# A stack of four graph layers on one core: rounds of sixteen graphs in place of eight, one product for the mean rows of two graphs, other orders of the engines' programs

**Trace summary.** How to read it: one execution, slowest core, us unless ns; L and a number is a source line. 1 busy time by engine, 2 the same in 40 slices (tenths; PEclk the granted TensorE clock), 3 DMA queues, 4 the chain that set the end, 5 groups by cost and what they waited for, 6 DMA issues and landing times.

```text
span 310.1 us, 8197 instructions
## 1 busy us (share of the span) xinstructions
PE 287.2 (93%) x2314; PEld 263.1 (85%) x2314; DVE 270.9 (87%) x1355; ACT 262.0 (84%) x877; POOL 230.8 (74%) x363
## 2 busy tenths in 40 slices
PE   0699999999999999899999999899999999989991
PEld 0589887899979988799988988799997998879991
DVE  1679999979999999987999999987899999987776
ACT  1697898878999799887999789887899879987893
POOL 3877686699985778689986787679988587678910
PEclk9999999999999999999999999999999999999997
DMA  4925330000011850000011471000011100000003
GB/s 108 276 86 181 126 103 2 0 1 3 19 52 52 266 162 0 2 2 2 3 52 54 140 254 51 0 3 0 2 38 51 54 3 0 1 3 0 2 28 115
DMA packets 15983, 17.80 MB, mean 57 GB/s; under 512 B 2752, under 2 KB 11840, under 8 KB 15936
## 3 DMA queue, kind: packets, MB, share of 16 engines
q1 hardware_dynamic: 15936, 17.25, 18.1%
HBM read 13.05 MB, written 4.19 MB: 56 GB/s over the span
## 4 chain that ended last, share of the span: by engine, by line
PE 70%; ACT 22%; DVE 3%; issue 3%; SPq 1%; DMA 1%; ACTq 0%; DVEq 0%
PE bank L917 20%; PE bank L866 9%; PE bank L870 8%; PE bank L845 7%; PE bank L818 5%; PE bank L889 5%; PE bank L903 5%; ACT relu_y L513 4%; ACT expy L512 4%; ACT val L475 4%; ACT hT L444 3%; PE bank L914 3%; PE bank L877 2%; PE bank L872 2%; ACT edgesT L463 2%
## 5 line engine op out<-in xcount | busy, mean ns | idle before, releaser
L352 POOL TENSOR_TENSOR rs<-ve,minus_half 128x2 f32<-128x2 f32 x128 | 90.6, 709 | 54.7 <-DVE ve L584 53.8
L917 PE MATMUL bank<-val,pT 128*128 128x129 f32 x512 | 74.7, 275 | 0.0
L640 DVE SCALAR_TENSOR_TENSOR pT<-bank,val,edgesT 128x256 f32<-128x256 f32 x128 | 55.7, 477 | 14.2 <-PE bank L877 13.5
L917 PEld LDWEIGHTS bank<-val,pT 128*128 128x128 f32 x512 | 68.0, 193 | 0.0
L364 POOL TENSOR_TENSOR h<-h,rs 128x256 f32<-128x256 f32 x96 | 61.4, 640 | 5.0
L570 DVE BATCH_NORM_STATS2 st<-x 128x6 f32<-128x128 f32 x192 | 46.1, 281 | 0.5
L475 ACT ACTIVATE val<-bank,val 128x128 f32<-128x128 f32 x128 | 44.7, 444 | 0.0
L845 PE MATMUL bank<-w_gat,hT 128*128 128x131 f32 x256 | 41.7, 286 | 2.4 <-ACT hT L444 1.2
L358 POOL TENSOR_TENSOR h<-x,mv 128x256 f32<-128x256 f32 x64 | 39.5, 617 | 4.8
L845 PEld LDWEIGHTS bank<-w_gat,hT 128*128 128x128 f32 x256 | 34.3, 194 | 6.6 <-issue 4.2
L818 PE MATMUL bank<-ident,h 128*128 128x128 f32 x192 | 38.3, 282 | 0.2 <-DVE h L589 0.2
(11 more groups left out here) (78 smaller groups left out, 717.1 us busy)
## 6 DMA issues: line engine op xcount, KB each, us to landing
edges<-in_adj SPq DMA_DIRECT2D x32, 256.0 KB, 3.6
xin<-in_x SPq DMA_DIRECT2D x32, 128.0 KB, 2.6
out_x<-result SPq DMA_DIRECT2D x32, 128.0 KB, 1.7
w_rel<-in_L_gnn_weight SPq DMA_DIRECT2D x1, 256.0 KB, 4.6
w_gat<-in_L_gnn_W SPq DMA_DIRECT2D x2, 64.0 KB, 2.0
a_gat<-in_L_gnn_a SPq DMA_DIRECT2D x4, 0.5 KB, 2.1
a_rel<-in_L_gnn_a SPq DMA_DIRECT2D x4, 0.5 KB, 3.2
bias<-in_L_gnn_bias SPq DMA_DIRECT2D x1, 64.0 KB, 4.6
```

Source lines behind the costliest of these rows:

```text
L352: pool.tensor_tensor(rs[:, k], ve[:, k], minus_half[:, :], ALU.pow).then_inc(rs_ready, 1)
L640: last = dve.scalar_tensor_tensor(pT[:, n % 4, u], bank_z(n)[:, 0], val[:, k, u, D + 2:D + 3], edgesT[:, k, u], ALU.max, ALU.mult)
L917: last = pe.matmul(bank_o(n)[:, t], pT[:, n % 4, u, t * P:(t + 1) * P], values[:, u], start=(u == 0 and layer == 1), stop=(u == T - 1), sk ...
```

**Starting point.**

- time, median of 3 runs: 312.04 us (311.93 to 312.7)
- the profiled execution: 311.94 us, span 310.1 us
- busy: PE, PEld, DVE, ACT, POOL: 287.2, 263.1, 270.9, 262.0, 230.8 us
- PE in the chain of waits: 70% of the span (ACT 22%, DVE 3%)
- PE at L796 waiting for the load of a_gat, at the start: 5.7 us
- ACT at L468 waiting for PE at L847: 19.2 us in 32 waits
- one graph in layer 1, from one group of L917 products in the chain to the next: 2.63 us (114.40 to 117.03)
- one graph in layer 3, the same: 2.17 us (291.37 to 293.54)
- PE at 299.8 us: the end of the steady stream of products; 10 us of tail follow
- granted TensorE clock: full speed up to the last slice

**Task.**

```python
# x [32, 256, 128], adj [32, 256, 256] int32 (0 or 1)
for layer in (0, 1, 2, 3):
    h = maximum(layernorm(x), 0)
    if layer in (0, 3):            # graph attention
        Wh = h @ W
        e = leaky_relu((Wh @ a1)[:, :, None] + (Wh @ a2)[:, None, :], 0.2)
        out = softmax(where(adj > 0, e, -9e15)) @ Wh
        if layer == 3: out = elu(out)
    if layer == 1:                 # a relation for each edge type; with adj in (0, 1) only the first counts
        e = leaky_relu((h * a0) @ h.T, 0.2)
        out = softmax(where(adj == 1, e, -9e15)) @ h
    if layer == 2:                 # out = sum over relations r of (adj == r) @ h @ weight[r] + bias
        out = (adj == 1) @ h @ weight[0] + bias
    x = x + out
```

**Patch.**

- A round holds sixteen graphs (WIDE), so there are two rounds. What lives through several layers (x1, absent, edgesT, the statistics) has sixteen buffers, the loaded x (XS) and h (HS) twelve. The scratch tiles of the general version lie in those of the fast one.
- SyncE's loads and stores are a pipeline of their own, with lags; the first twelve loads of x run one ahead of those of the edges.
- The two mean rows of a pair of graphs come from one product of two columns (VB), by the second graph of the pair, and are copied once.
- The weights of layers 0 and 3 are loaded by ScalarE's queue, the two parts of `a` in one load; the four scalings of `a` come before the product, so that one product and one copy give all four extra columns. An exponential of one column is computed ahead.
- Semaphores z_put and z_taken are split by layer.
- The lags and the order of the stages are others on VectorE, ScalarE, GpSimd and TensorE.
- NORM_LIMIT, a bound in the flag, is 5 in place of 8.

```diff
-NORM_LIMIT = 8.0
+NORM_LIMIT = 5.0
...
 TINY = 2.0 ** -64
+VB = 2
 
 
 
 
 SLOTS = 8
+HS = 12
+XS = 12
+WIDE = 16
 ROUNDS = B // SLOTS
 
 ALL, ATTEND, GATS, NORMED, MULTI_REL, RGCN_REL = (0, 1, 2, 3), (0, 1, 3), (0, 3), (1, 2), (1,), (2,)
 NOT_LAST, FIRST, LAST = (0, 1, 2), (0,), (3,)
 
-ORDER = [(layer, rnd * SLOTS + k) for rnd in range(ROUNDS) for layer in range(4) for k in range(SLOTS)]
+ORDER = [(layer, first + k) for first in range(0, B, WIDE) for layer in range(4) for k in range(WIDE)]
 UNIT = {unit: n for n, unit in enumerate(ORDER)}
...
-        xin = sb("xin", [P, SLOTS, T, D])
-        x1 = sb("x1", [P, SLOTS, T, D])
+        xin = sb("xin", [P, XS, T, D])
+        x1 = sb("x1", [P, WIDE, T, D])
         edges = sb("edges", [P, SLOTS, T, N], i32)
-        absent = sb("absent", [P, SLOTS, T, N], bf16)
-
-        h = sb("h", [P, SLOTS, T, 1 + D])
+        absent = sb("absent", [P, WIDE, T, N], bf16)
...
-            for k in range(SLOTS):
+            def load_first(k):
+                sp.dma_start(edges[:, k].rearrange("p t n -> p (t n)"), adj_v[k]).then_inc(edges_loaded[k], 16)
+
+            for k in range(XS):
                 sp.dma_start(xin[:, k].rearrange("p t d -> p (t d)"), x_v[k]).then_inc(x_loaded[k], 16)
-                if k == 0:
-                    for i, (w, a) in enumerate(((w0, a0), (w3, a3))):
-                        sp.dma_start(w_gat[i][:, 0:D], w).then_inc(gat_loaded, 16)
-                        sp.dma_start(a_gat[i][:, 0:1], a[0:D, :]).then_inc(gat_loaded, 16)
-                        sp.dma_start(a_gat[i][:, 1:2], a[D:2 * D, :]).then_inc(gat_loaded, 16)
-                sp.dma_start(edges[:, k].rearrange("p t n -> p (t n)"), adj_v[k]).then_inc(edges_loaded[k], 16)
-                if k == 3:
-                    for r, m in enumerate((m0, m1, m2, m3)):
-                        sp.dma_start(a_rel[:, r:r + 1], m.rearrange("(p o) -> p o", o=1)).then_inc(loaded, 16)
+                if 1 <= k <= SLOTS:
+                    load_first(k - 1)
+            for r, m in enumerate((m0, m1, m2, m3)):
+                sp.dma_start(a_rel[:, r:r + 1], m.rearrange("(p o) -> p o", o=1)).then_inc(loaded, 16)
             sp.dma_start(w_rel[:, :, :], w2.rearrange("r i o -> i r o")).then_inc(loaded, 16)
             sp.dma_start(bias[:, :], b2.rearrange("(o d) -> o d", o=1).to_broadcast([P, D])).then_inc(loaded, 16)
 
...
+            def load_x(n, layer, g):
+                if g + XS < B:
+                    sp.wait_ge(o_taken, nth(NOT_LAST, n))
+                    sp.dma_start(xin[:, g % XS].rearrange("p t d -> p (t d)"), x_v[g + XS]).then_inc(x_loaded[g % XS], 16)
+
+            def load_edges(n, layer, g):
+                k = g % SLOTS
+                if g + SLOTS < B:
+                    sp.wait_ge(absent_ready, nth(FIRST, n))
+                    sp.dma_start(edges[:, k].rearrange("p t n -> p (t n)"), adj_v[g + SLOTS]).then_inc(edges_loaded[k], 16)
+
+            def store(n, layer, g):
+                k = g % SLOTS
+                sp.wait_ge(result_ready, nth(LAST, n))
                 sp.dma_start(out_v[g], result[:, k].rearrange("p t d -> p (t d)")).then_inc(stored[k], 16)
 
-            for rnd in range(ROUNDS):
-                if rnd + 1 < ROUNDS:
-                    for k in range(SLOTS):
-                        load((rnd + 1) * SLOTS + k)
-                for k in range(SLOTS):
-                    store(rnd * SLOTS + k)
+            pipeline([(load_x, SP_LAG, FIRST), (load_edges, SP_LAG, FIRST), (store, SP_LAG + 1, LAST)])
...
             def subtract_mean(n, layer, g):
                 k = g % SLOTS
 
                 pool.wait_ge(rs_ready, nth(ALL, n))
-                pool.tensor_tensor(h[:, k, :, 0:D], (xin if layer == 0 else x1)[:, k],
-                                   mv[:, k, :, 0:1].to_broadcast([P, T, D]), ALU.subtract).then_inc(less_mean, 1)
+                if n >= HS:
+                    pool.wait_ge(o_put, nth(ALL, n - HS))
+                pool.tensor_tensor(h[:, n % HS, :, 0:D], xin[:, g % XS] if layer == 0 else x1[:, g % WIDE],
+                                   mv[:, g % WIDE, :, 0:1].to_broadcast([P, T, D]), ALU.subtract).then_inc(less_mean, 1)
 
...
             def add_bias(n, layer, g):
                 k = g % SLOTS
                 pool.wait_ge(o_taken, nth(NOT_LAST, UNIT[1, g]))
-                pool.tensor_tensor(xb[:, k], x1[:, k],
+                if g % WIDE >= SLOTS:
+                    pool.wait_ge(o_taken, nth(NOT_LAST, n - SLOTS))
+                pool.tensor_tensor(xb[:, k], x1[:, g % WIDE],
                                    bias[:, :].rearrange("p (o d) -> p o d", o=1).to_broadcast([P, T, D]),
                                    ALU.add).then_inc(xb_ready, 1)
...
-            pipeline([(subtract_mean, 1, MULTI_REL), (subtract_mean, 1, FIRST),
-                      (inverse_deviation, 0, FIRST), (add_bias, 0, RGCN_REL),
-                      (scale_deviation, 1, MULTI_REL), (inverse_deviation, 0, RGCN_REL),
-                      (subtract_mean, 1, LAST), (scale_deviation, 1, FIRST),
-                      (inverse_deviation, 0, MULTI_REL), (scale_deviation, 1, LAST),
-                      (inverse_deviation, 0, LAST)])
+            pipeline([(inverse_deviation, 8, FIRST), (inverse_deviation, 8, LAST),
+                      (scale_deviation, 9, LAST), (inverse_deviation, 8, MULTI_REL),
+                      (scale_deviation, 9, FIRST), (subtract_mean, 8, FIRST),
+                      (inverse_deviation, 8, RGCN_REL), (subtract_mean, 8, LAST),
+                      (subtract_mean, 8, MULTI_REL), (scale_deviation, 9, MULTI_REL),
...
+            for i, (w, a) in enumerate(((w0, a0), (w3, a3))):
+                act.dma_start(w_gat[i][:, 0:D], w).then_inc(gat_loaded[i], 16)
+                act.dma_start(a_gat[i][:, :], a.rearrange("(c p) o -> p (c o)", c=2), allow_slow_non_contiguous=True).then_inc(gat_loaded[i], 16)
             act.wait_ge(ident_ready, 7)
-            act.wait_ge(wT_done, 2)
+            act.activation(junk[:, 0:1], ones[:, :], ACT.Exp)
             for i in range(2):
-                last = act.activation(w_gatT[i][:, :], ps_w[:, i * D:(i + 1) * D], ACT.Copy)
-            last.then_inc(wT_ready, 1)
-
-            act.wait_ge(wa_done, 2)
-            act.activation(norms[:, :], ps_w[:, 256:260], ACT.Square).then_inc(norms_ready, 1)
+                act.wait_ge(gat_loaded[i], GAT_WEIGHTS)
+                act.activation(a_four[i][:, 0:1], a_gat[i][:, 1:2], ACT.Copy)
+                act.activation(a_four[i][:, 1:2], a_gat[i][:, 0:1], ACT.Copy, scale=1 - SLOPE)
+                act.activation(a_four[i][:, 2:3], a_gat[i][:, 1:2], ACT.Copy, scale=SLOPE - 1)
+                act.activation(a_four[i][:, 3:4], a_gat[i][:, 1:2], ACT.Copy, scale=SLOPE).then_inc(a_scaled, 1)
+                act.wait_ge(wT_done, i + 1)
+                act.activation(w_gatT[i][:, :], ps_w[i][:, 0:D], ACT.Copy).then_inc(wT_ready, 1)
             for i in range(2):
-                act.activation(w_gat[i][:, D:D + 1], ps_w[:, 257 + 2 * i:258 + 2 * i], ACT.Copy)
-                act.activation(w_gat[i][:, D + 1:D + 2], ps_w[:, 256 + 2 * i:257 + 2 * i], ACT.Copy, scale=1 - SLOPE)
-                act.activation(w_gat[i][:, D + 2:D + 3], ps_w[:, 257 + 2 * i:258 + 2 * i], ACT.Copy, scale=SLOPE - 1)
-                last = act.activation(w_gat[i][:, D + 3:D + 4], ps_w[:, 257 + 2 * i:258 + 2 * i], ACT.Copy, scale=SLOPE)
-            last.then_inc(constants, 1)
+                act.wait_ge(wa_done, i + 1)
+                act.activation(w_gat[i][:, D:D + 4], ps_w[i][:, 256:260], ACT.Copy).then_inc(constants, 1)
+            for i in range(2):
+                last = act.activation(norms[:, 2 * i:2 * i + 2], ps_w[i][:, 256:258], ACT.Square)
+            last.then_inc(norms_ready, 1)
 
...
             def exponentials_of_s(n, layer, g):
                 k = g % SLOTS
                 act.wait_ge(v_put, nth(GATS, n))
                 act.activation(val[:, k, :, D:D + 3], bank_v(n)[:, :, D:D + 3], ACT.Exp).then_inc(exps_ready, 1)
-                act.activation(vsum[:, n % 4:n % 4 + 1], bank_vsum(n), ACT.Copy, scale=TINY)
+                if k % VB == VB - 1:
+                    act.activation(vsum[:, k - VB + 1:k + 1], bank_vsum(n), ACT.Copy, scale=TINY).then_inc(vsum_ready, 1)
...
+            pipeline([(scale_hT, 6, MULTI_REL), (take_hT, 5, MULTI_REL), (take_mh, 8, RGCN_REL),
+                      (scale_v, 7, FIRST), (take_pT, 8, MULTI_REL), (exponentials, 7, MULTI_REL),
+                      (upper_part, 6, MULTI_REL), (exponentials_of_s, 6, FIRST), (scale_v, 7, LAST),
+                      (exponentials_of_s, 6, LAST), (take_hT, 5, FIRST), (mask_edges, 4, FIRST),
+                      (take_hT, 5, LAST), (elu_parts, 9, LAST), (take_edgesT, 5, FIRST),
+                      (normalize, 5, RGCN_REL)])
...
-            pipeline([(add_eps, 1, FIRST), (residual, 8, RGCN_REL), (statistics, 0, FIRST),
```

(89 more changed lines are left out.)

134 lines of the change are left out of this document (63 added, 71 removed).

**Estimate beforehand.** TensorE, 93% busy, was taken to bound the kernel, with VectorE and ScalarE some per cent behind. The sum was 312 - 8 (layer changes) - 3 (mean row) - 2.5 (start) = 298.5 us, range 291 to 307.

**After the run.** Change in run time: -4.2%.

The kernel after takes 299.55 us (median of 5 runs, 299.4 to 300.12), 0.9579 of the time before, with a 95% interval of 0.9553 to 0.9605. That is 12.5 us faster; 298.5 us were predicted. The profiled execution has a span of 297.7 us.

What follows compares the result with a forecast made beforehand.

Steps and rivals of the forecast that it cites:

- fewer changes of layer: Where one layer gives way to the next: rounds of sixteen have 7 changes for 15, saving an estimated 8 us.
- the shared mean row: TensorE products and ScalarE copies: 32 of 64 products of 0.12 us go, 3.7 us, of which 3 counted.
- the start: Ahead of the stream: loads on another queue, an early activation and one scaled copy bring it forward by 2.5 us.
- The new orders: All layers: in-order engines might wait for each other, 0.15 us more for each of 128 steps, 19 us; slower 0.08.
- loss of 18 us: Whole stream: 289 us real against 271 for 32 graphs, some 18 us lost where layers give way to the next.
- the steady steps of a layer: TensorE's time for one graph: 2.37, 2.63, 1.31 and 2.17 us in layers 0 to 3, 271 us for 32 graphs.
- its way to the slower side: Longer pure stages leave layer 2 to VectorE and GpSimd, and engines wait: about 318 us; chance of slower 0.08.
- The change from layer 3 to layer 0: Last graphs of layer 3 meet first of layer 0: ScalarE has both layers' work, 3.09 us a graph against 2.37.
- the deduction for VectorE close behind: Mean row: of 3.7 us saved only 3 were counted, since VectorE is close behind TensorE.
- The table load of 1.28 us: Start: ScalarE's first step at L418 took 1.28 us, though both copies need 0.45; an early activation should help.
- The tail: End of the kernel: it stays as it is, with no gain in the sum.

**Why the prediction was right in time and wrong in its main reason.**

The time, 299.55 us, lay 1 us from the forecast of 298.5 and well in its range. Its sum had three terms: 8 us from fewer changes of layer, 3 from the shared mean row, 2.5 from the start. The largest did not come from what it named. The new orders, which stood in the prediction only as a risk and in the sum with nothing, gave 8.8 us, and it is luck that this is the size of the term that failed.

**What the change is worth and where it comes from.** The main cause is the new order of the stages on the four compute engines, with longer distances between dependent stages on VectorE, which rounds of sixteen allow. With everything else of the change in place and only the old orders and lags, the kernel took 308.34 us; with the new ones 299.55, so they give 8.8 of the 12.5 us. The rest is the shared mean row and the start, which with the old orders and rounds of eight gave 4.1 us: 2.5 by the trace from the third graph on, and the other 1.6 ahead of it by an estimate. VectorE's and ScalarE's programs are both needed, and VectorE's does not do it by itself. With VectorE's old program put back the kernel took 345.2 us, with ScalarE's 307.2 us; with VectorE's new program as the only new one it took 306.8 us. No such run was made for GpSimd's and TensorE's programs, so their share is not shown.

**The failed step: "half as many changes of layer, so nearly half of the loss of 18 us goes, 8 us".** With the old orders, rounds of sixteen took 308.34 us and rounds of eight 308.27, so the count of layer changes by itself gave nothing that stands out of the spread of 2 to 3 us. The prediction held that the steady steps of a layer (1.31 us in layer 2, 2.17 in layer 3) would go on for twice as many graphs, because they had been read from the first graphs of each stage. Those graphs lived on a lead: the products ran ahead of VectorE's slower pace. In rounds of sixteen with the old orders VectorE's residuals in layer 2 stood 1.57 us apart from the second graph on, and the output products kept 1.31 us only up to the seventh; in layer 3 the step rose from the seventh graph on to 2.4 to 3.1 us. What the fewer changes saved, the longer stages lost, together with one wait of 1.8 us for a load of edges. The 18 us were also too much for the changes alone: from the first output product to the last the kernel before took 285.5 us, 14 and not 18 above the 271 of the steady steps. The rest is the time ahead of the first output product. The prediction had named VectorE and GpSimd in layer 2 as its way to the slower side. With the old orders the longer stage did fall to their pace there, though the kernel as a whole did not get slower by it; with the new orders it did not.

**What the new orders do.** In the kernel after, layer 2 keeps 1.31 us for twelve graphs in a row. VectorE and GpSimd there, in order of time:

```profile
103.87 0.16 DVE L588 TENSOR_SCALAR ve<-mv 128x2 f32<-128x2 f32 x1
103.94 0.15 DVE L598 SCALAR_TENSOR_TENSOR nb<-mv,rs 128x2 f32<-128x2 f32 x1
104.01 0.24 DVE L582 BATCH_NORM_AGGREGATE mv<-st 128x2 f32<-128x6 f32 x2
104.17 0.45 DVE L574 BATCH_NORM_STATS2 st<-x 128x6 f32<-128x128 f32 x2
104.84 0.42 DVE L664 TENSOR_TENSOR x<-bank,xb 128x256 f32<-128x256 f32 x1 [0.22 <-PE bank L914]
```

```profile
103.60 0.71 POOL L346 TENSOR_TENSOR rs<-ve,minus_half 128x2 f32<-128x2 f32 x1
104.26 0.74 POOL L369 TENSOR_TENSOR xb<-x,bias 128x256 f32<-128x256 f32 x1
```

The aggregation mv now reads statistics of one step earlier and starts under the tail of nb, and it comes ahead of the next statistics. In all of VectorE's stream, counting each instruction from the end of the one before it, mean_and_variance takes 20.1 us in place of 28.1, and statistics 49.0 in place of 52.6, with the same instructions. The small nb takes 0.15 us here, with GpSimd's xb beside the statistics and not beside it. With the old orders it took 0.47 us beside xb. VectorE even has 0.22 us to wait for TensorE. In layers 2 and 3 this and the better-spaced programs of the other engines give 10.5 us against the old orders with the same wide rounds (5.2 and 5.3 us, both halves), the first output product comes 1.65 us earlier (TensorE's products were at full pace from 14.2 us in place of 16.05, so the orders need not be the cause of this part), and layers 0 and 1 give 3.2 us back: that is the 9.0 us between the two spans (306.7 and 297.7).

**Why it needs the wide rounds.** The new program has the residual of a graph ten steps behind its statistics. The statistics of a layer read what the residual of the layer before wrote, on the same engine. With eight graphs in a round they would stand two steps ahead of it in the program, and VectorE would wait for itself. The old program (residual at lag 8, statistics at lag 0) just fits eight. So the rounds are the room for the orders. This is read from the code; no kernel with eight graphs and the new lags was run. How much of the 8.8 us needs the smaller number of layer changes beside the orders is therefore not shown.

**The change from layer 3 to layer 0.** The prediction read rightly that ScalarE set it, 3.09 us for a graph with both layers' work. It is now 2.64 us, and the chain of waits lies on VectorE (its products pT come every 2.64 us). But the slow steps are more: from the ninth graph of layer 3 on a graph takes 2.3 to 2.8 us, from the twelfth to the fifteenth 2.64. Such a change now comes once and not three times. With ScalarE's old order the last steps took 3.5 us.

**The mean row: 3 us predicted, 4.0 measured.** A product and a copy for each graph, put back into the kernel after, took 303.57 us. The price of a product (0.12 us) times 32 gives 3.7, and with the new orders the deduction for VectorE close behind was not needed. With the old orders it was: rounds of eight with the shared row, everything else but the orders new, took 278.2 us from the third graph to the last output product, 2.5 us less than the kernel before. It does not show in layer 0 (2.37 and 2.365 us for a graph) because the step of TensorE's new program is 0.065 us longer: with the old orders and the shared row a graph took 2.37 and 2.23 us in turn, mean 2.30. Of this, 0.05 us is the place of the edges: the four products with the weights (L851) take 0.50 us behind the bfloat16 transposes of the edges, in all 23 cases of the kernel after, and 0.45 us behind a float32 product, in all 30 cases without a wait. Moving those transposes behind the product with the weights removed this and still made the kernel 13.8 us slower, most of it by a loop of waits between TensorE and ScalarE.

**The start: 2.5 us predicted.** In the whole change the first output product comes 3.0 us earlier. But the new start alone in the kernel before took 312.93 us against 312.37, no gain within 0.4%. The table load of 1.28 us did leave the path, as predicted. Two things were not seen. The second pair of loads on ScalarE's queue lands late beside the large ones: the last took 4.4 to 5.4 us in place of 2.05. And TensorE's first products run at half pace, 0.22 us apart in place of 0.11, until a moment that differs from trace to trace: 15.8 us in the kernel before, 14.2 in the kernel after, 21.4 in the profiled execution of the new start alone. There the stream began 0.57 us earlier than before, and its first output product still came 0.94 us later. What sets that moment is not shown, so it is also open how much of the 3.0 us belongs to the new start.

**The tail** was predicted to stay, and it did, 5.98 us in both.

**What to carry to other kernels.**

- A steady step read from the first graphs of a short stage can rest on a lead of the other engines. Before a stage is made longer, sum each engine's work for one item of that stage, and look in the trace at the distance of each engine's own steps, not only at the output's: here layer 2 gave a graph every 1.31 us for seven graphs while VectorE needed 1.57 us for each.
- In a pipeline of in-order engines the orders belong together. One engine's list put back cost 7.6 us (ScalarE's) and 45.6 us (VectorE's), and one stage moved within its step 13.8 us. Here the new lists, with one more step between dependent stages on VectorE and the buffers to allow it, gave 8.8 us, and half as many changes of layer with the old lists nothing that stood out of the spread.
- Compare the first products of two traces before a change of the start is judged: here the moment from which TensorE's products run at full pace lay anywhere from 12.7 to 21.4 us.
- A small load that all else waits for should go first in time, not only on a queue of its own. In the kernel after, the first pair of small loads took 2.6 us to land, and the second pair, issued 0.5 us later beside the first load of edges, 4.2 and 4.4 us. No kernel that put both pairs first was run.

**What the runs showed of the hardware.**

**A small instruction of VectorE held up by one of GpSimd.** With the old orders and rounds of sixteen, 15 of the 32 nb (128x2, two inputs in SBUF) took 0.39 us or more beyond the end of the one before them, and every one of the 15 ended within 0.02 us of the end of an add_bias xb of GpSimd. In the kernel before no nb did, in the kernel after three did, each to the end of a pass of GpSimd over x. The residual, which reads one input from PSUM, ran beside xb in its usual 0.39 us. The Trainium skill says of this, in "SBUF — State Buffer", section "SBUF: two separate sides", that GpSimd shares a port pair with VectorE, that a VectorE instruction with two SBUF inputs needs it against a GpSimd instruction that reads SBUF, and that whoever comes second is fully blocked. The traces agree for these passes. They do not for GpSimd's power (L346), which reads SBUF too: in the kernel after 8 nb stood wholly inside one and took at most 0.16 us. In layer 2 this came to 0.32 us for each graph (0.47 in place of 0.15), more than the 0.26 us by which the step was too long.

**A dependent pair costs the overlap.** Behind other work the first mv of a pair starts 0.08 us before the end of the instruction ahead of it (median of 125 in the kernel after), so the two overlap. Behind the statistics that it reads it starts 0.15 us after their end (median of 32 in the kernel before).

**A float32 product behind bfloat16 ones.** The four products with the weights take 0.50 us to the start of what follows them when they stand behind the bfloat16 transposes of the edges, and 0.45 us behind a float32 product, in all 23 and all 30 cases without a wait in the kernel after (from 25 us on).

**Half pace at the start.** In all ten traces products of one form on TensorE start 0.22 us apart at first and 0.11 us apart later. The change comes at 12.7 to 21.4 us, and the rows of the granted clock do not show it.
